# One event list over halves of time for two RWKV layers, and a last attention that makes its scores twice

## The chip, the cores and the metric

The kernel runs on one Trainium2 chip with 8 cores. A core has TensorE (PE, with PEld for its weight loads), VectorE (DVE), ScalarE (ACT), GpSimd (POOL) and SyncE (SP, which here only issues DMAs). The engines run their own instruction streams and meet at semaphores. The metric is the device time of the slowest core in microseconds, as the median of several executions.

## The reference

Four layers run one after another on 4 batch elements of 512 rows and 512 channels. Cut to what matters:

```python
# layer 0: grouped attention, 32 query heads, 8 key heads, head width 16
attn = softmax(einsum('bkgld,bksd->bkgls', q, k) * scale + mask)
x = layernorm(attn_out @ Wo + bo + hidden) * gamma + beta
...
# layers 1 and 2 (RWKV), 32 heads of 16: xa = layernorm(x), sx = shift(xa) - xa
t = tanh((xa + sx * maa_x) @ maa_w1)          # five ranks of 32
xw, xk, xv, xr, xg = xa + sx * (maa + t @ maa_w2)
w = exp(-exp(time_decay + tanh(xw @ decay_w1) @ decay_w2))
r, k, v, g = xr @ Wr.T, xk @ Wk.T, xv @ Wv.T, silu(xg @ Wg.T)
def step(s, inp):                              # over the 512 rows of time
    a = k_l[..., :, None] * v_l[..., None, :]
    out = einsum('bhs,bhst->bht', r_l, faaaa * a + s)
    return a + w_l[..., None] * s, out
x = x + groupnorm(outs) * g @ Wo.T
x = x + sigmoid(xr2 @ fWr.T) * (square(relu(xk2 @ fWk.T)) @ fWv.T)
...
# layer 3: 16 heads of 32, 1024 keys (512 of the context, 512 of x), queries from x
attn = softmax(where(mask, q @ kmat / 32, -inf));  y = attn @ v @ out_w + out_b + x
out = gelu(rmsnorm(y) @ mlp_w1 + mlp_b1) @ mlp_w2 + mlp_b2 + x
```

## The kernel before

Two cores share a batch element. Each computes layers 0 to 2 for all 512 rows (with channels on the 128 partitions in four tiles, or rows on the partitions in four tiles), and layer 3 for its own 256 query rows. The stages run one after another. `nc.all_engine_barrier()` stands between layer 0 and the RWKV layers (L500), and before layer 3 (L1319). All matmuls in fp32 are two instructions.

Layer 0 (`layer0`, L131): SP and ACT issue the loads. `wq`, the query weights, comes as one DMA of ACT (L427), `xT` and the bias `bq` by SP. PE projects a key tile, then the first query tile (L246), and so on. At the end PE multiplies `oT` by Wo for four row tiles (L321), DVE adds the residual and normalises (L330 to L341), POOL adds bias and beta (L483, L492).

The RWKV layers (`rwkv`, L692): `timeline` (L601) joins, for each of the two layers (an "item"), the units of a lead (`lead_units`: LayerNorm, turning to channels, token shift, lora, mixes, first decay, value, key and receptance tiles), a scan (`scan_events`) and a back (`back_units`: W_O, second LayerNorm, the gemms FK, FR, FV). Every engine walks this list and skips what isn't its own. Nothing of one unit group stands beside the next: lead, scan and back follow each other.

In the scan there are 64 recurrence rows in a layer (4 channel tiles times 16). For two rows, PE spreads the values over the partitions (L805, K=32 matmuls in f32r into two PSUM banks, double buffered); DVE multiplies by the key into `rw_kv` (L956, 128x1024) and runs two scans over all 512 columns of time (L962, `tensor_tensor_scan` with decay and `rw_kv` in SBUF); POOL multiplies the states by the receptance (L1235); PE reads four rows by placing matmuls (L816) into bank 4. `GROUP_AT` puts the group steps (bonus, group norm, gate: L826 to L845, L974 to L1001) of a channel tile behind its reads; `beside_units` puts the remaining gemms beside the scan. Gemms (L880, L882) are 128 by 128 by 512, sixteen matmuls a weight, into a ring of three banks (5 to 7) which ACT (L1164) or DVE (L1062, L1066) empties. Weights come by SP into a ring of four 1 MB slots (L776). Mixes: L898, L1048.

Layer 3 (`layer3`, L1323): PE turns latents and queries, projects them (L1508) and the values (L1531). To make fp32 scores from f32r matmuls, each projection is split into a high and a low part (ACT L1793, POOL L1860), stored to DRAM (`k_parts`, `q_parts`) and fetched back by `fetch` (L1464, four DMAs a head) as a stack of 96 rows. Per head and 128 queries PE makes scores (L1564, two of 512 columns), DVE masks and finds the row maximum (L1722), ACT exponentiates (L1806), PE transposes (L1551), DVE and ACT copy (L1704, L1799), and PE multiplies by the values in four column groups (L1577); a fold per four heads (L1585, L1592) adds the parts and applies the denominators. Then W_O (L1610) and the MLP (L1627 to L1640).

## Time and profile before

| what | us |
|---|---|
| median of 3 runs | 1102.31 |
| lowest and highest run | 1098.93, 1122.48 |
| span of the profiled execution (its slowest core, 2) | 1111.2 |
| spans of all cores in it | 1092.2 to 1111.2 |
| busy in it: PE, DVE, POOL, ACT | 899.0, 655.4, 355.9, 348.4 |

The profile is of one execution on core 2. Its span runs from the first to the last instruction; the time of a run is a little more. A share of busy time over the span is an average over stages with different limits, so the views by stage matter most. The granted clock is TensorE's, as a share of its full 2.4 GHz. Busy times of PE are modelled: pipelined matmuls overlap, and the time of a train of them is better read from its length in the timeline.

### The profile page before, as it was taken

How to read it: one execution, taken by the hardware profiler on the slowest of the kernel's cores; microseconds unless marked ns; L12 is line 12 of the kernel's file. 1: busy time of each engine (PE TensorE's matmuls, PEld its weight loads, DVE VectorE, ACT ScalarE, POOL GpSimd, SP SyncE). 2: the span in 40 equal slices, each digit the busy share in tenths (PEclk: the TensorE clock that was granted, in tenths of full speed). 3: DMA queues.
4: the chain of work that ended last, by engine and by line, in shares of the span. 5: the costliest groups of instructions: out<-in, count | busy, mean ns of one | idle time of the engine just before them, and what ended most of it. 6: DMA issues, size and time to landing. Idle time of an engine off the chain costs nothing. (4 is left out here: it accounts for less than half of the span.)

```text
span 1111.2 us, 10205 instructions; the slowest of 8 cores (1092.2 to 1111.2 us)
## 1 busy us (share of the span) xinstructions
PE 899.0 (81%) x3488; PEld 439.2 (40%) x3488; DVE 655.4 (59%) x960; ACT 348.4 (31%) x733; POOL 355.9 (32%) x265
## 2 busy tenths in 40 slices
PE   5889898588878866899998778856779976667898
PEld 2555554233323322444433223312343533334487
DVE  2588886644998898240344998897320425445432
ACT  1598886111113201021122113301020215344342
POOL 0101000343876666021343877665031220000000
PEclk9899999788877865688898877875779887788999
DMA  7470000320000410031210000310101345421121
GB/s 207 94 189 2 1 2 1 101 90 0 1 0 1 151 38 0 1 111 45 69 38 0 1 0 1 114 38 1 38 6 70 129 142 159 136 69 66 61 76 38
DMA packets 19235, 63.49 MB, mean 57 GB/s; under 512 B 3216, under 2 KB 8080, under 8 KB 14480
## 3 DMA queue, kind: packets, MB, share of 16 engines
q1 hardware_dynamic: 18176, 58.90, 17.4%
q10 hardware_dynamic: 1008, 3.95, 1.1%
q8 instruction: 28, 0.46, 0.2%
q14 instruction: 23, 0.19, 0.1%
HBM read 55.11 MB, written 7.73 MB: 57 GB/s over the span
## 5 line engine op out<-in xcount | busy, mean ns | idle before, releaser
L1235 POOL TENSOR_TENSOR rw_S<-rw_S,rw_recept 128x512 f32<-128x512 f32 x128 | 197.8, 1560 | 105.5 <-DVE rw_S L962 95.1
L962 DVE TENSOR_TENSOR_SCAN rw_S<-rw_decay,rw_s,rw_kv 128x512 f32<-128x512 f32 x128 | 202.3, 1610 | 2.3
L882 PE MATMUL psum<-rw_xm,weights 128*128 128x512 f32 x320 | 176.3, 706 | 13.0 <-POOL rw_xm L1275 6.0
L882 PEld LDWEIGHTS psum<-rw_xm,weights 128*128 128x128 f32 x320 | 72.0, 231 | 116.2 <-issue 110.6
L455 ACT ACTIVATE l_p<-l_nz,l_nmax 128x512 f32<-128x512 f32 x128 | 91.4, 717 | 26.8 <-DVE l_nmax L400 26.4
L273 PE MATMUL psum<-ident,l_p 128*128 128x128 f32 x512 | 81.6, 284 | 14.8 <-ACT l_pT L447 13.4
L956 DVE TENSOR_TENSOR rw_kv<-psum,rw_key 128x1024 f32<-128x1024 f32 x64 | 78.2, 1221 | 22.1 <-PE psum L805 19.5
L400 DVE CUSTOM_DVE_ANT_0 l_nz<-psum,l_mask 128x512 f32<-128x512 f32 x128 | 82.9, 684 | 2.9 <-PE psum L282 2.3
L805 PE MATMUL psum<-rw_value_parts,pick 32*128 32x512 f32 x256 | 50.8, 495 | 39.8 <-DVE rw_kv L956 39.8
L273 PEld LDWEIGHTS psum<-ident,l_p 128*128 128x128 f32 x512 | 61.2, 144 | 53.9 <-ACT l_pT L447 32.7
L1722 DVE CUSTOM_DVE_ANT_0 l_nz<-psum,l_mb 128x1024 f32<-128x1024 f32 x32 | 39.0, 1221 | 42.1 <-PE psum L1564 40.4
L1066 DVE TENSOR_TENSOR rw_sx<-psum,rw_sx 128x512 f32<-128x512 f32 x8 | 5.5, 692 | 88.6 <-PE psum L880 88.6
L1048 DVE SCALAR_TENSOR_TENSOR rw_xm<-psum,rw_vec,rw_sx 128x512 f32<-128x512 f32 x40 | 29.8, 746 | 47.2 <-PE psum L898 45.0
L1806 ACT ACTIVATE l_p<-l_nz,l_nmax 128x1024 f32<-128x1024 f32 x32 | 36.8, 1150 | 59.7 <-DVE l_nmax L1722 59.6
L1564 PE MATMUL psum<-l_stack 96*128 96x512 f32 x64 | 27.3, 516 | 32.9 <-DMA l_stack<-q_parts 31.1
L805 PEld LDWEIGHTS psum<-rw_value_parts,pick 32*128 32x128 f32 x256 | 20.9, 206 | 82.8 <-DVE rw_kv L956 57.8
L282 PE MATMUL psum<-l_ks,l_qs 96*128 96x512 bf16 x128 | 50.9, 401 | 2.4 <-DMA l_qs<-q_parts 2.3
L380 DVE COPY l_pT<-psum 128x512 f32<-128x512 f32 x64 | 44.1, 689 | 14.6 <-PE psum L273 14.5
L1275 POOL TENSOR_TENSOR rw_xm<-rw_xm,rw_xa 128x512 f32<-128x512 f32 x32 | 38.7, 1235 | 27.2 <-DVE rw_xm L1048 27.2
L816 PE MATMUL psum<-rw_S,places 128*32 128x512 f32 x256 | 43.7, 762 | 3.3 <-POOL rw_S L1235 3.3
L1551 PE MATMUL psum<-ident,l_p 128*128 128x128 f32 x256 | 42.5, 313 | 3.4 <-ACT l_p L1806 2.6
L1867 POOL TENSOR_TENSOR l_rms<-l_meansq,exponent 128x1 f32<-128x1 f32 x2 | 1.1, 558 | 133.4 <-ACT l_meansq L1827 133.4
(211 smaller groups left out, 1385.0 us busy)
## 6 DMA issues: line engine op xcount, KB each, us to landing
weights<-in_rw_w SPq DMA_DIRECT2D x16, 1024.0 KB, 5.8
k_parts<-l_parts SPq DMA_DIRECT2D x8, 512.0 KB, 5.2
l_stack<-k_parts SPq DMA_DIRECT2D x16, 256.0 KB
l_m<-in_l_m SPq DMA_DIRECT2D x4, 1024.0 KB, 13.5
l_m<-in_l_m SPq DMA_DIRECT2D x8, 512.0 KB, 3.8
weights<-in_l_wk SPq DMA_DIRECT2D x2, 1024.0 KB, 6.3
weights<-in_l_wv SPq DMA_DIRECT2D x2, 1024.0 KB, 5.3
l_stack<-k_parts SPq DMA_DIRECT2D x16, 128.0 KB
```

Source lines behind the costliest of these rows:

```text
L273: mm = pe_.transpose(ps[:, lt * P:(lt + 1) * P], pr[:, n % (3 * LT), s * P:(s + 1) * P], ident[:, :])
L282: pe_.matmul(bank[n % 3], qs[:, head(h), lt * P:(lt + 1) * P], ks[:, head(h) // HEADS_K, :], start=True, stop=True).then_inc(sem["scores_m ...
L380: dve_.tensor_copy(pT[:, k % TURNED, :], bank[3 + place[("turn", k)] % 3]).then_inc(sem["pT_dve"], 1)
L400: dve_.tensor_tensor_reduce(out=nz[:, n % 3, :], in0=bank[n % 3], in1=mask[:, n % LT, :], scale=-1.0, scalar=3.0e38, op0=ALU.add, op1=ALU. ...
L455: act_.activation(pr[:, n % (3 * LT), :], nz[:, n % 3, :], ACT.Exp, scale=-1.0, bias=nmax[:, n:n + 1], accum_out=den[:, n:n + 1]).then_inc ...
L805: mm = pe_.matmul(bank[pair % 2 * 2 + jj % 2], pick[rows, jj // 4, :], value_parts[rows, g % 2, part, :], start=part == 0, stop=part == 1)
L816: mm = pe_.matmul(bank[4][32 * q:32 * q + 32, :], places[:, 24 - 8 * r:56 - 8 * r], S[:, (4 * a + q) % SLOTS, 0:L], start=r == 0, stop=r == 3)
L882: mm = pe_.matmul(ps, weight[:, k, m * P:(m + 1) * P], x[:, k, :], start=k == 0, stop=k == CT - 1)
L956: dve_.tensor_tensor(kvb[:, :, :], psum[:, pair % 2 * 2 * BANK:(pair % 2 + 1) * 2 * BANK].rearrange("p (a l) -> p a l", a=2), key[:, g, :] ...
L962: dve_.tensor_tensor_scan(S[:, T % SLOTS, 1:L + 1], decay_[:, g % DECAYS, :], kvb[:, T % 2, :], s0[:, g, j:j + 1], ALU.mult, ALU.add).then ...
L1235: pool_.tensor_tensor(S[:, T % SLOTS, 0:L], S[:, T % SLOTS, 0:L], recept[:, g, :], ALU.mult).then_inc(sem["rS_ready"], 1)
L1551: mm = pe_.transpose(ps[:, (i * QT + lt) * P:(i * QT + lt + 1) * P], pr[:, (h * QT + lt) % (2 * QT), s * P:(s + 1) * P], ident[:, :])
```

## The change

Layer 0 keeps its attention, but its out-projection and LayerNorm become events of the RWKV list (`out`, `sum`, `shift0`, `pow0`, `gamma`, `beta`; class `Tail` holds their tiles in the memory of `of_context`). The barrier behind layer 0 goes: SP, ACT and POOL wait for `oT_ready` instead. `wq` is loaded in two DMAs, its first 128 columns and the rest.

The RWKV layers are four items, a layer times a half of time (`LC` = 256 columns); the order of the items is layer 1 first half, layer 1 second half, layer 2 first half, layer 2 second half. Each event has an engine and a key, a hand-set number of beats (32 beats an item, two a quad of recurrence rows), and each engine walks its own events in the order of the keys. So the lead of an item stands beside the scan of the item before (`LEAD_START` against 32 beats), and the back of an item beside the scan of the next (`BACK_START`); only the lead of item 0 lies ahead of the scans, and the back of item 3 (and the end of that of item 2) behind them. A quad of four rows is: eight spread matmuls of 256 columns in K=32, one DVE product in place in PSUM (128x1024), four scans of 256 columns that read the product from PSUM, two POOL multiplies of 128x512. The last state column is carried to the other half (`carry`, `s1`). `rw_kv` is gone. Gemms whose moving side is time have 256 columns (R, K, V, G, FK), the others 512 (O, FR, FV and layer 3's LK, LV); a gemm is issued as two events, `begin` and `gemm`. Group steps run on two channel tiles of 256 columns at once. Mixes run in row groups of 32. SP loads the weights in the same ring of four, now for four items.

Layer 3 drops the parts, the DRAM round trip, the transposes of the probabilities and the fold. Per four heads (head r in row group r) PE makes scores in fp32 with K=32 twice: once with queries on the output's partitions, 512 keys at a time, for the row maxima (event `a`; DVE `max`), and once with keys on the output's partitions, 256 queries wide (`keys_scores`), to which a three-row f32r matmul adds mask and maximum; ACT's exponential then writes the transposed probabilities at once. Values are in four column groups, accumulated over all keys (`mix`); denominators come from a matmul with ones over sums that POOL adds. Wo and the first MLP weights are loaded at the start of layer 3.

```diff
                 elif i == 1:
                     pe_.wait_ge(sem["q_loaded"], 3 * 16)
+                elif i == 2:
+                    pe_.wait_ge(sem["q_rest_loaded"], 16)
...
-            for dst, src, signal in ((cT[:, :, :], t["cT"], "k_loaded"), (wq[:, :, :], t["l0_wq"], "q_loaded"),
+            for dst, src, signal in ((cT[:, :, :], t["cT"], "k_loaded"), (wq[:, :, 0:P], t["l0_wq"][:, :, 0:P], "q_loaded"),
+                                     (wq[:, :, P:C], t["l0_wq"][:, :, P:C], "q_rest_loaded"),
                                      (mask[:, :, :], t["mask"], "mask_loaded")):
...
-        nc.all_engine_barrier()
...
+        for engine in (sp_, act_, pool_):
+            engine.wait_ge(late["oT_ready"], CT)
...
+LC = L // 2
+CM = LC // P
+ITEMS = 2 * NL
+QUADS = CT * RS // 4
+DUOS = CT // 2
+BEATS = 2 * QUADS
...
+SCAN_AT = {"spread": -3.592, "first": -5.969, "product": 2.579, "scan": (3.208, 3.491), "rs": (0.734, 1.222),
+           "carry": 0.963, "read": 1.579}
...
+LEAD_START = (-12.491, 20.517, 52.466, 84.475)
+BACK_START = (41.133, 73.143, 121.294, 202.274)
...
+def scan_plan(item):
+
+    at, offset, plan = BEATS * item, SCAN_AT, []
+    for n in range(QUADS):
+        qn, t = item * QUADS + n, at + 2 * n
+        plan += [(t + offset["spread"], "PE", ("spread", qn)), (t + offset["first"], "ACT", ("first", qn)),
+                 (t + offset["product"], "DVE", ("product", qn))]
+        for half in range(2):
+            plan += [(t + offset["scan"][half], "DVE", ("scan", qn, half)), (t + offset["rs"][half], "POOL", ("rs", qn, half))]
+        if item % 2 == 0:
+            plan.append((t + offset["carry"], "ACT", ("carry", qn)))
+        if n % 2:
+            plan.append((t + offset["read"], "PE", ("read", qn // 2)))
+    for d in range(DUOS):
+        for kind, late in GROUP_AT.items():
+            plan.append((at + BEATS // DUOS * d + late, GROUP_ENGINE[kind], (kind, item, d)))
...
+def stage_plan(item):
+
+    at, offset = BEATS * item, STAGE_AT
+    plan = scan_plan(item)
+    for name, w in (("k", W_K), ("v", W_V), ("r", W_R)):
+        plan += gemm_plan(at + offset[name], item, w, 1)
+    plan += [(at + offset["split"], "ACT", ("split", item, 1)), (at + offset["split_low"], "POOL", ("split_low", item, 1))]
+    for u in range(2):
+        plan += gemm_plan(at + offset["g"][u], item, W_G, u)
+    if item in (0, ITEMS - 1):
+        for m in range(LT):
+            plan += gemm_plan(at + offset["lk" if item == 0 else "lv"][m], ITEMS, W_LK if item == 0 else W_LV, m)
+    return plan + lead_plan(item) + back_plan(item)
...
+    plan = tail_plan()
     for item in range(ITEMS):
-        events += lead_units(item) + scan_events(item) + back_units(item)
-    return events
...
+        plan += stage_plan(item)
+    return [(engine, e) for _, _, engine, e in sorted((key, n, engine, e) for n, (key, engine, e) in enumerate(plan))]
...
+                if qn >= 2:
+                    pe_.wait_ge(sem["state_ready"], at("DVE", "scan", qn - 2, 1))
+                elif qn == 0:
+                    pe_.wait_ge(sem["x_moments"], at.latest(*(("DVE", "sum", m) for m in range(LT))))
+                if n % 8 == 0:
+                    pe_.wait_ge(sem["high_ready"], at("ACT", "split", item, n // 8))
+                    pe_.wait_ge(sem["low_ready"], at("POOL", "split_low", item, n // 8))
+                for i in range(2):
+                    for part in range(2):
+                        for b in range(2):
+                            jj = PROCESSED[4 * r + 2 * i + b]
+                            rows = slice(32 * (jj % 4), 32 * (jj % 4) + 32)
+                            mm = pe_.matmul(bank[qn % 2 * 2 + b][:, i * LC:(i + 1) * LC], pick[rows, jj // 4, :],
+                                            value_parts[rows, duo % 2, part, g % 2 * LC:(g % 2 + 1) * LC],
+                                            start=part == 0, stop=part == 1)
                 mm.then_inc(sem["spread_mm"], 1)
...
+            def product(qn):
+                item, n = divmod(qn, QUADS)
+                g = n // 4
+                if n % 8 == 0:
+                    dve_.wait_ge(sem["ring_act"], at("ACT", "evac", item, W_K, n // 8))
+                dve_.wait_ge(sem["spread_mm"], at("PE", "spread", qn))
+                quad = psum[:, qn % 2 * 2 * BANK:(qn % 2 + 1) * 2 * BANK].rearrange("p (a l) -> p a l", a=4)
+                dve_.tensor_tensor(quad, quad, key[item % 2][:, g, :].unsqueeze(1).broadcast_to([P, 4, LC]),
+                                   ALU.mult).then_inc(sem["kv_ready"], 1)
+
+            def scan(qn, half):
+                item, n = divmod(qn, QUADS)
+                g, r = divmod(n, 4)
+                if half == 0:
+                    dve_.wait_ge(sem["kv_ready"], at("DVE", "product", qn))
+                    if n % 8 == 0:
+                        dve_.wait_ge(sem["ring_act"], at("ACT", "decay_exp", item, n // 8))
+                    if qn >= 4:
+                        dve_.wait_ge(sem["read_mm"], at("PE", "read", qn // 2 - 2))
+                        if (qn - 4) // QUADS % 2 == 0:
+                            dve_.wait_ge(sem["carried"], at("ACT", "carry", qn - 4))
+                    if item == 0 and n == 0:
+                        dve_.wait_ge(sem["consts_loaded"], 16 * (NL + 2))
+                    if item % 2:
+                        dve_.wait_ge(sem["carried"], at("ACT", "carry", qn - QUADS))
+                for b in range(2):
+                    i = 2 * half + b
+                    mm = dve_.tensor_tensor_scan(S[:, (4 * qn + i) % SLOTS, 1:LC + 1], decay[item % 2][:, g, :],
+                                                 bank[qn % 2 * 2 + b][:, half * LC:(half + 1) * LC],
+                                                 state(item)[:, g, 4 * r + i:4 * r + i + 1], ALU.mult, ALU.add)
+                mm.then_inc(sem["state_ready"], 1)
...
+                    x = {W_FK: fk, W_K: xm[KEY], W_V: xm[VALUE], W_R: xm[RECEPT], W_G: xm[GATE]}[w]
+                    m = 2 * u + part
+                    for k in range(CT):
+                        mm = pe_.matmul(ps[:, part * LC:(part + 1) * LC], weight[:, k, m * P:(m + 1) * P], x[:, k, :],
+                                        start=k == 0, stop=k == CT - 1)
...
+            def scores(e):
+                ps, (_, g, n) = free_tile(e), e
+                lt, half, r = n // 8, n // 4 % 2, n % 4
+                rows = slice(PD * r, PD * r + PD)
+                pe_.wait_ge(sem["tile_dve"], at("DVE", "take_q", g))
+                if half == 0:
+                    pe_.wait_ge(sem["ck_ready"], at("DVE", "ck", g))
+                    keys = context_keys[rows, g, :]
+                else:
+                    pe_.wait_ge(sem["tile_act"], at("ACT", "take_k", g))
+                    keys = kT[rows, g, :]
+                pe_.matmul(ps, qT[rows, g, lt * P:(lt + 1) * P], keys, start=True, stop=True).then_inc(sem["tile_mm"], 1)
...
+            def keys_scores(g, kp):
+                pe_.wait_ge(sem["rows_ready"], 1)
+                pe_.wait_ge(sem["tile_act"], at("ACT", "row", g))
                 for i in range(2):
...
+                    s = 2 * kp + i
+                    cols = slice(i * LQ, (i + 1) * LQ)
+                    for r in range(4):
+                        rows = slice(PD * r, PD * r + PD)
+                        if i == 0 and (g or kp):
+                            pe_.wait_ge(sem["exp_ready"], n_exp(g, kp, r) - 4)
+                        keys = (context_keys[rows, g, s * P:(s + 1) * P] if s < LT
+                                else kT[rows, g, (s - LT) * P:(s - LT + 1) * P])
+                        pe_.matmul(bank[r][:, cols], keys, qT[rows, g, :], start=True, stop=False)
+                    for r in range(4):
+                        rows = slice(PD * r, PD * r + 3)
+                        mm = pe_.matmul(bank[r][:, cols], key_rows[rows, s * P:(s + 1) * P], top_rows[rows, g % 2, :],
+                                        start=False, stop=True)
+                        if i:
+                            mm.then_inc(sem["b_mm"], 1)
...
+            def mix(g, kp):
+                pe_.wait_ge(sem["exp_ready"], n_exp(g, kp, 3))
+                if kp == 0 and g:
+                    pe_.wait_ge(sem["norm_ready"], at("DVE", "norm", g - 1))
+                for i in range(2):
+                    s = 2 * kp + i
+                    if s >= LT:
+                        pe_.wait_ge(sem["tile_act"], at("ACT", "take_v", s - LT))
+                    for r in range(4):
+                        mm = pe_.matmul(bank[7][PD * r:PD * r + PD, 0:LQ], values(s)[:, g * P + PD * r:g * P + PD * r + PD],
+                                        pT[:, (KP * g + kp) % 3, r, i * LQ:(i + 1) * LQ], start=s == 0, stop=s == KT - 1)
+                mm.then_inc(sem["pv_mm"], 1)
...
-        def fetch(h):
-
-            m, i = h // 4, h % SR
-            if h >= SR:
-                sp_.wait_ge(sem["scores_mm"], (h - SR + 1) * QT)
-            if h % 4 == 0:
-                for n in range(3 * m, 3 * m + 3):
-                    sp_.wait_ge(sem[f"parts_stored{n % 2}"], 16 * (n // 2 + 1))
-            d = slice(h * PD, (h + 1) * PD)
-            q, k = stack[:, i, 0:LQ], stack[:, i, LQ:]
-            for dst, src in ((k[0:PD, :], chip.k3_parts[0, d, :]),
-                             (k[PD:3 * PD, :], chip.k3_parts[:, d, :]),
-                             (q[0:2 * PD, :], chip.q3_parts[:, d, :]),
-                             (q[2 * PD:3 * PD, :], chip.q3_parts[1, d, :])):
-                sp_.dma_start(dst, src).then_inc(sem[f"stacked{i}"], 16)
```

## Rows read from the trace of the kernel before

**Rows 1.** The list of cores: span of each and its mean granted TensorE clock.

```profile
core 2: 1111.2 us, clock 0.842
...
core 5: 1096.8 us, clock 0.864
```

**Rows 2.** Busy time by stage, core 2: stage, length, PE, PEld, DVE, ACT, POOL (instructions), granted clock, DMA share, GB/s.

```profile
39.00:190.00 151.00, 135.50 (x928) 79.02 (x926) 124.91 (x336) 131.10 (x333) 11.95 (x10) 0.97 0.17 44
...
211.00:272.50 61.50, 46.37 (x107) 19.66 (x108) 24.29 (x37) 10.69 (x18) 22.85 (x21) 0.79 0.27 86
272.50:438.40 165.90, 128.73 (x423) 48.92 (x421) 154.55 (x125) 33.90 (x67) 120.27 (x77) 0.75 0.10 32
438.40:454.00 15.60, 8.77 (x28) 4.86 (x29) 3.68 (x9) 2.39 (x6) 2.35 (x2) 0.50 0.00 1
454.00:543.00 89.00, 89.00 (x178) 38.43 (x177) 18.29 (x29) 11.43 (x18) 14.04 (x13) 0.80 0.19 59
543.00:603.50 60.50, 56.74 (x138) 23.20 (x137) 24.20 (x36) 13.91 (x23) 24.09 (x21) 0.93 0.11 35
...
785.00:861.00 76.00, 64.13 (x144) 29.05 (x143) 17.82 (x28) 9.38 (x14) 15.07 (x14) 0.88 0.12 42
861.00:916.00 55.00, 44.89 (x123) 24.22 (x124) 17.93 (x28) 9.77 (x17) 12.57 (x12) 0.88 0.41 136
916.00:1043.00 127.00, 90.80 (x622) 52.28 (x621) 65.65 (x120) 60.50 (x106) 0.73 (x1) 0.84 0.30 95
1043.00:1111.20 68.20, 60.88 (x248) 48.37 (x248) 22.46 (x37) 23.17 (x47) 1.12 (x2) 0.95 0.20 70
```

**Rows 3.** The same view, 470 to 530 us, of core 2, then of core 5.

```profile
470.00:530.00 60.00, 60.00 (x127) 26.29 (x127) 11.67 (x19) 11.43 (x18) 10.25 (x10) 0.81 0.27 85
...
470.00:530.00 60.00, 59.97 (x151) 27.15 (x150) 14.15 (x23) 11.34 (x18) 14.05 (x13) 1.00 0.25 87
```

**Rows 4.** Groups by line: engine, operation, out<-in, shapes, count | busy us, mean ns | idle before, releasers.

```profile
L962 DVE TENSOR_TENSOR_SCAN rw_S<-rw_decay,rw_s,rw_kv 128x512 f32<-128x512 f32 x128 | 202.3, 1610 | 2.3
L1235 POOL TENSOR_TENSOR rw_S<-rw_S,rw_recept 128x512 f32<-128x512 f32 x128 | 197.8, 1560 | 105.5 <-DVE rw_S L962 95.1 <-ACT rw_decay L1195 10.4
...
L400 DVE CUSTOM_DVE_ANT_0 l_nz<-psum,l_mask 128x512 f32<-128x512 f32 x128 | 82.9, 684 | 2.9 <-PE psum L282 2.3 <-ACT l_p L455 0.5
...
L1564 PE MATMUL psum<-l_stack 96*128 96x512 f32 x64 | 27.3, 516 | 32.9 <-DMA l_stack<-q_parts 31.1 <-DVE l_nmax L1722 1.0 <-issue 0.8
```

**Rows 5.** Four lines alone: shortest/median/longest duration in ns, first and last start.

```profile
L962 DVE TENSOR_TENSOR_SCAN rw_S<-rw_decay,rw_s,rw_kv x128: 1251/1344/2223, 273.7 to 767.4; 128x512 f32<-128x512 f32 x128
...
L956 DVE TENSOR_TENSOR rw_kv<-psum,rw_key x64: 1206/1224/1226, 272.5 to 762.6; 128x1024 f32<-128x1024 f32 x64
...
L1040 DVE SCALAR_TENSOR_TENSOR rw_xm<-rw_sx,rw_vec,rw_xa x8: 740/1516/1526, 221.0 to 557.1; 128x512 f32<-128x512 f32 x8
...
L1048 DVE SCALAR_TENSOR_TENSOR rw_xm<-psum,rw_vec,rw_sx x40: 719/750/752, 237.2 to 617.8; 128x512 f32<-128x512 f32 x40
```

**Rows 6.** Timeline of PE: start us, us from first to last, instructions [idle before <-releaser].

```profile
18.89 14.00 PE L246 MATMUL psum<-l_xT,l_wq 128*128 128x512 f32 x32 [2.24 <-DMA l_bq<-in_l_bq]
...
339.72 0.73 PE L805 MATMUL psum<-rw_value_parts,pick 32*128 32x512 f32 x4
...
345.57 1.07 PE L816 MATMUL psum<-rw_S,places 128*32 128x512 f32 x8
...
831.54 13.90 PE L880 MATMUL psum<-weights,rw_xm 128*128 128x512 f32 x32
...
926.35 0.66 PE L1577 MATMUL psum<-l_pT,of_context 128*32 128x256 f32 x8
```

**Rows 7.** The chain that ended last, in order of time: start us, us, what.

```profile
926.17 15.23 DMA l_stack<-q_parts
...
1070.65 3.45 PE psum L1627 x16
```

**Rows 8.** Timeline of DVE around the start of layer 1.

```profile
194.55 0.69 DVE L330 TENSOR_TENSOR rows<-psum,rows 128x512 f32<-128x512 f32 x1 [3.86 <-PE psum L321]
...
272.48 1.23 DVE L956 TENSOR_TENSOR rw_kv<-psum,rw_key 128x1024 f32<-128x1024 f32 x1 [9.74 <-PE psum L805]
```

More of the change, by code:

```diff
@@ L17 @@
 NBANK = 8
-LAG0, LAG3 = 3, 2
+LAG0 = 3
 NCORES = 8
@@ new lines, in norm_plan @@
+def norm_plan(at, where, item, offset):
+    plan = [(at + offset["stats"][m], "DVE", ("stats", where, item, m)) for m in range(CM)]
+    for engine, kind in (("DVE", "aggr"), ("ACT", "shift"), ("POOL", "pow"), ("DVE", "scale"), ("POOL", "column")):
+        plan.append((at + offset[kind], engine, (kind, where, item)))
+    for u in range(2):
+        for engine, kind in (("PE", "turn"), ("ACT", "turned"), ("POOL", "sx")):
+            plan.append((at + offset[kind][u], engine, (kind, where, item, u)))
+    if item % 2 == 0:
+        plan.append((at + offset["save"], "POOL", ("save", where, item)))
+    return plan
@@ L761, in sp, with halves @@
+        def halves(tile):
+            return ring(tile).rearrange("p (a l) -> p a l", a=2)
         def sp():
@@ new lines, in out @@
+            def out(m):
+                for c in range(CT):
+                    mm = pe_.matmul(bank[m], tail.oT[:, c, m * P:(m + 1) * P], tail.wo[:, c, :],
+                                    start=c == 0, stop=c == CT - 1)
+                mm.then_inc(sem["out_mm"], 1)
+            pe_.wait_ge(tail.sem["oT_ready"], CT)
+            pe_.wait_ge(tail.sem["late_loaded"], 5 * 16)
+            for engine, e in events:
+                if engine != "PE":
+                    continue
+                if e[0] == "out":
+                    out(e[1])
+                elif e[0] == "spread":
@@ L1426, in layer3, with tile, n_exp @@
+        takers = [("ACT", "take_lat", c) for c in range(CT)]
+        def tile(e):
+            return bank[4 + at.index[e] % 3]
+        def n_exp(g, kp, r):
+            return 4 * (KP * g + kp) + r + 1
         M2_LAG = 4
```

2042 lines of the change are left out of this document (1060 added, 982 removed).

## The prediction

> **What bounds the kernel now.** I read the spans of the cores first. Core 2, which the profile shows, needed 1111.2 us and core 5 1096.8 [rows 1]. The median of the runs is 1102.31, so the profiled execution lies 0.8% above it, and core 2's surplus is its own. Next I read the busy time of each engine by stage [rows 2]. The reader is to see that the limit changes from stage to stage. In the scan of layer 1 (272.5 to 438.4) DVE is busy 154.6 of 165.9 us while PE has 37 us idle. In the stages around it (lead 1, back 1, lead 2, back 2) PE sets the pace and DVE works 18 to 24 us in each. In the group tail (438.4 to 454) nobody works half the time and the clock is 0.50. Layer 2 repeats the pattern: scan 603.5 to 769.5, tail to 785. So the recurrence is 650 us (211 to 861) in which PE-bound and DVE-bound stages stand one behind the other. In the last attention (916 to 1043) PE is busy 90.8 of 127 us and no engine more. The rows by line name its wait: the scores at L1564 sat 31.1 us for the DMA that brings keys and queries back from DRAM [rows 4], and the chain of waits has transfers of about 15 us there [rows 7]. The MLP is PE-bound and untouched.
>
> The change overlaps the two kinds of stage, and takes the DRAM round trip out of the last attention. I cost it at the full clock and add the clock afterwards.
>
> **Unit prices.** From the timeline of PE [rows 6]: an fp32 matmul of 512 columns is two instructions, 13.90 us for 32, so 0.87 us. From the chain [rows 7], 16 instructions of 256 columns took 3.45, so 0.43 a matmul: two halves cost what one whole did. A spread for two state rows took 0.73; the new one issues eight K=32 matmuls of 256 columns for four rows, and I take 0.9. A read of four rows took 1.07 for 512 columns, so 0.54 for 256.
>
> The product stays a 1024-wide DVE instruction with an input from PSUM: 1.22 [rows 5]. A scan of 256 columns out of PSUM does not exist in the trace. Below, half of the shortest old scan is 0.63; above, half of the mean is 0.80 (median 1.344, up to 2.223) [rows 4, 5]. The old scan reads two SBUF operands and is the one that stretches while POOL's L1235 runs; the product, with one PSUM operand, stays within 1.206 to 1.226 through the same stretch. The new scan is of the product's kind, so I take 0.66.
>
> The rows show the same split elsewhere: L1048 (PSUM operand) takes 719 to 752 ns, L1040 (two SBUF operands) 740 to 1526 [rows 5]. The Trainium skill, in "SBUF — State Buffer", section "Who interferes with whom", says that a DVE instruction with at most one SBUF input does not contend with GpSimd and one with two does; the trace agrees. By this rule the 256 scans cost 0.66 each; without it they would cost 0.80 and the DVE term would be 36 us more over the four items.
>
> **One item (a layer, half the time).** PE: 80 matmuls of 256 columns 34.4, 24 of 512 20.9, 16 spreads 14.4, 16 reads 8.6. Lora, ranks, decay and mixes: lead 2 has 56.7 us of PE at clock 0.93 [rows 2], less about 28 for its seven gemm tiles and transposes, leaves 28.7, at full clock 26.7, for an item half, 13.4. Groups: the tail has 8.8 at clock 0.50, 4.4 at the full one, for a group of one head tile; with its coefficient product 4.65, and an item has two such (two tiles of half the time): 9.3. Transposes 2. Sum 103. DVE: 16 quads of 1.22 + 4 x 0.66 = 3.86 give 61.8. All its other work in a layer is 154.6 less 32 products and 64 scans (39 + 101), plus lead 24.3, tail 3.7, back 18.3, together 61, so 30 an item. Sum 92. POOL (128 instructions of 1.56 [rows 4] become 128 of the same width) stays near 71 and ACT below that: neither binds.
>
> **How they overlap.** The busiest engine filled 0.93 of scan 1 (DVE) and 0.75 of lead 1 (PE) [rows 2]. With two engines nearly level I take the middle, 0.85. The list gives four stretches between the first and last product. Scan 0 has the gemms of item 0, the lead of item 1 and the key gemm of layer 3, but no back: PE 103 - 29 + 14 = 88, DVE 83: 100 us. Scans 1 and 2 each have a back and a lead beside them: PE 103, so 122 each (111 to 137). Scan 3 has no lead: PE 65, DVE 72, at 0.9 80 us.
>
> Ahead of them: PE makes the out-projection as now, but the first half needs only two of its four tiles, whose sums come from 194.55 on [rows 8]; add beta on POOL and the norm starts near 204 rather than at 211. The lead took 61.5 us [rows 2] for 512 columns; half is 31, and I add 6 for the chain of short instructions that does not halve. The first product starts at 241 (was 272.48 [rows 8]). Behind them: the rest of back 2 (FK, FR, FV 21) and 7 of the values hide the last group's 15.6, 28 together; then back 3, half of back 2's 76 [rows 2], 38: 66 us. The end of the recurrence is 241 + 100 + 122 + 122 + 80 + 66 = 731; it was 861.
>
> **Layer 0.** The split of wq gains nothing: the first query tile waited 2.24 us for bq, not for wq [rows 6]; bounds 0 and 2. The barrier's removal is in the 204. SP issues the first weights after oT is ready; the 35 us until the first gemm hide them. Without that cover a weight's transfer would stand in the lead. SP loads 32 weights for the four items where it loaded 16; with about 440 us of PE work in the recurrence some 13 us lie behind each, and the DMA share in scan 1 is 0.10 [rows 2].
>
> **Last attention.** Gone: the round trip, transposes, folds, their copies. Per four heads (a quarter) PE has 16 scores for the maxima (14.0 one after another), 32 again with keys stationary plus 32 three-row matmuls of the spread's kind (13.8, and 3.8 at 0.12, above the 0.09 that half of a spread matmul shows), values 8 x 0.66 = 5.3 [rows 6], denominators half of that, 2.6, maxima spread about 0.6. The first three run on four row groups. If those do not overlap it is 40 us. Reads and values on four column groups do: eight read instructions take 1.07 where 8 x 0.434 would be 3.5, a factor 3.25, which gives 18. The two row groups of the spread show only 0.73 for four. Between, I take 2.2: 22.9, with stalls 24.8. DVE's 16 maxima of 0.684 [rows 4] (11) stay below, as does ACT. The projections ahead of the first exponentials keep most of their PE work (44.9 of 55 us now [rows 2]) without the DMA waits: 43. So 43 + 4 x 24.8 = 142, from 116 to 203; it was 55 + 127 = 182. MLP 68 as now; its weights arrive earlier, hidden either way.
>
> **Sum.** 731 + 142 + 68 = 941. Clock: lead 2, PE 94% busy, ran at 0.93 [rows 2]; 7% of the 206 us of PE in scans 1 and 2 is 14. Outside the span 2, the lowest run (1098.93) over core 5's span. 957 us.
>
> **Rivals.** (a) The clock sinks when all cores are dense. In 470 to 530, PE full, core 2 shows 0.81 and core 5 1.00 [rows 3]; back 1 thus took core 2 89 us. If the new recurrence runs at 0.81 of 2.4 GHz throughout, PE 103 becomes 127, of which the waits hide more (0.9): scans 1 and 2 +19 each, scan 0 +18, tail +11, lead +6: +73, 1030 us. For it: density rises. Against it: 39 to 190 is 90% busy at 0.97, and six of eight cores stayed at full clock. The Trainium skill ("TensorE: Matmul & The Clock Gate", Part 1) says that a die falls to 13/16 once three of its cores run dense matmuls; here two cores show this level and two of the same die do not, so the trace bears it out in part.
> (b) Row groups do not overlap: last attention 203 instead of 142, 1018 us.
> (c) Other side: PE and DVE take turns instead of overlapping. PE's queue is in order, a spread waits behind whatever gemm the list puts ahead, and the scan behind the spread, with two quads of PSUM between. Fully in turn the four stretches are 171 + 195 + 195 + 137 = 698 instead of 424, and the time 1217 us. It is slower by over 2% (1124) from 605 on, two thirds of the way; from 561 to 605 it is within 2%. Against it: scan 1 packs DVE's 154.6 and PE's 128.7 into 165.9.
>
> **How the numbers follow.** Forecast 0.63, (a) 0.18, (b) 0.08, (c) within 2% 0.05 and slower 0.06. So faster 0.89, same 0.05, slower 0.06; 2% is about what a measurement of this kernel can tell from no change. Forecast's own range: at 0.93, last attention 116 and no clock loss, 957 - 27 - 26 - 14 = 890; at 0.75 +47, 1004. To hold 8 in 10 it takes in (a) and (b): 885 to 1040.
>
> **What would show it.** Right: first product near 241 us, products at 1.22 and scans near 0.66 without spread, 424 us from first to last product, DVE over 70% busy there, no DMA in the last attention's chain, 142 us for it. Wrong: scans of 0.8 or more, PE idle on product or scan and DVE idle on spreads in the same stretch (c), a granted clock near 0.81 on most cores (a), or scores' matmuls starting one after another (b).

## The result, and the profile after

The changed kernel takes 962.38 us (median of 4 runs, 948.92 to 975.51); the kernel before took 1104.8 beside it. The ratio is 0.8602, with a 95% interval from 0.8481 to 0.8723. The profiled run took 953.71 us, 952.4 of it span. The forecast was 957. The ratio, here and below, leaves out the executions in which a die was slowed, and the medians do not, so it is not the quotient of the medians.

The list of cores of the changed kernel (span, mean granted clock); it answers to [rows 1]:

```profile
core 1: 921.7 us, clock 0.942
core 2: 948.5 us, clock 0.904
...
core 7: 952.4 us, clock 0.897
```

30.7 us lie between core 1 and core 7, and cores with the lower clock are the longer ones. So I read two cores throughout: core 7, which set the time, and core 1, which kept its clock.

Busy time by stage of the changed kernel, core 7 (columns as in [rows 2]). The stages are: from each item's first product to the next one's (scans 0 to 2), scan 3, the tail to the end of the recurrence, the last attention in two parts, the MLP.

```profile
246.70:350.90 104.20, 98.49 (x516) 62.73 (x517) 80.69 (x120) 25.70 (x74) 60.39 (x53) 0.78 0.14 51
350.90:467.80 116.90, 107.83 (x599) 70.23 (x600) 95.07 (x144) 32.80 (x74) 66.55 (x62) 0.90 0.24 81
467.80:584.90 117.10, 106.84 (x599) 69.53 (x600) 95.49 (x145) 34.15 (x87) 67.48 (x61) 0.91 0.21 73
584.90:669.80 84.90, 75.23 (x445) 50.91 (x446) 79.92 (x112) 25.01 (x60) 46.50 (x42) 0.86 0.18 63
669.80:732.00 62.20, 59.72 (x185) 29.68 (x183) 13.98 (x28) 14.24 (x26) 13.29 (x15) 1.00 0.32 117
732.00:788.00 56.00, 49.37 (x143) 23.47 (x143) 18.34 (x53) 8.90 (x14) 1.15 (x1) 0.91 0.34 108
788.00:876.00 88.00, 80.97 (x891) 47.14 (x890) 46.00 (x119) 37.95 (x75) 36.25 (x8) 0.98 0.01 1
876.00:952.40 76.40, 69.17 (x248) 54.33 (x248) 22.88 (x38) 23.36 (x48) 1.11 (x2) 0.81 0.18 62
```

The same view of core 1, its own stages:

```profile
242.50:333.10 90.60, 82.88 (x516) 54.22 (x516) 80.41 (x119) 25.09 (x73) 59.64 (x53) 0.96 0.16 59
333.10:448.10 115.00, 105.10 (x599) 68.68 (x600) 94.38 (x145) 33.21 (x75) 67.45 (x63) 0.93 0.23 82
448.10:565.40 117.30, 107.02 (x599) 69.63 (x598) 95.43 (x144) 34.02 (x87) 67.38 (x61) 0.91 0.21 72
565.40:649.30 83.90, 71.99 (x445) 49.13 (x446) 79.34 (x112) 24.71 (x60) 46.54 (x42) 0.90 0.18 64
649.30:710.00 60.70, 59.13 (x185) 29.75 (x184) 13.28 (x27) 14.58 (x26) 11.90 (x13) 1.00 0.35 121
710.00:765.00 55.00, 49.35 (x145) 22.99 (x143) 19.13 (x54) 8.79 (x14) 2.52 (x2) 0.94 0.28 110
765.00:853.90 88.90, 80.97 (x891) 47.19 (x890) 46.91 (x118) 37.75 (x74) 36.28 (x8) 0.98 0.01 1
853.90:921.70 67.80, 59.83 (x248) 46.61 (x248) 23.63 (x39) 23.69 (x48) 1.12 (x2) 0.96 0.21 70
```

Three things are to be seen. First, in scans 1 and 2 PE is busy 105 to 108 of 115 to 117 us and DVE 94 to 95 in the same stretch; before, a lead stage had DVE at 24 of 61.5 and a scan had PE at 129 of 166 [rows 2]. Second, the last attention moves nothing by DMA in its second part (share 0.01; it was 0.30), and takes 55 + 88.9 = 143.9 us where 55 + 127 stood. Third, the two cores differ mainly where the clock differs: scan 0 at 0.78 and 0.96 (13.6 us) and the MLP at 0.81 and 0.96 (8.6 us); the first product is 4.2 us apart. Over all eight cores scan 0 took 90.6 to 90.8 us at 0.96, 93.5 at 0.93, and 104.2 and 105.7 at 0.78 and 0.77: the length follows the clock.

Groups by line of the changed kernel, core 7, which answer to [rows 4] (the scan is L1051, POOL's receptance product L1410):

```profile
L1410 POOL TENSOR_TENSOR rw_S<-rw_S,rw_recept 128x512 f32<-128x512 f32 x128 | 152.3, 1205 | 112.9 <-DVE rw_S L1051 87.9
L1051 DVE TENSOR_TENSOR_SCAN rw_S<-rw_decay,rw_s,psum 128x256 f32<-128x256 f32 x256 | 171.8, 729 | 3.3 <-ACT rw_decay L1349 1.6
```

The scan and the product alone, core 7 (shortest/median/longest), as in [rows 5]:

```profile
L1051 DVE TENSOR_TENSOR_SCAN rw_S<-rw_decay,rw_s,psum x256: 714/722/752, 248.0 to 669.1; 128x256 f32<-128x256 f32 x128
```

```profile
L1031 DVE TENSOR_TENSOR psum<-psum,rw_key x64: 1204/1221/1233, 246.7 to 665.9; 128x1024 f32<-128x1024 f32 x64
```

The scan no longer stretches: its longest is 752 ns, where the old one had a median of 1344 and went up to 2223. POOL gained too, 1560 to 1205 ns.

Timelines of core 1: of PE in scan 1 (gemms, a spread, then the read of two quads) and, below, of DVE (four scans in a row).

```profile
378.75 2.97 PE L929 MATMUL psum<-rw_xm,weights 128*128 128x256 f32 x13
...
388.52 0.74 PE L831 MATMUL psum<-rw_value_parts,pick 32*128 32x256 f32 x8
389.19 1.07 PE L845 MATMUL psum<-rw_S,places 128*32 128x256 f32 x16
```

```profile
243.73 2.66 DVE L1051 TENSOR_TENSOR_SCAN rw_S<-rw_decay,rw_s,psum 128x256 f32<-128x256 f32 x4
```

A spread costs 0.74 and the read of a quad 0.54. Four scans end 2.66 us after the first began, 0.665 each, where four single ones of 0.728 would be 2.91: in the trace they overlap at their ends, and the 0.72 of a single one is not its price.

### The profile page after: what moved, and what is told of

Read it like the earlier page. It is cut to its first block and busy times, and to the rows that moved or that the text cites. A ratio compares the mean times of both kernels' runs of the same rounds, so it can differ in the third digit from the quotient of the medians.

```text
span 952.4 us, 13145 instructions; the slowest of 8 cores (921.7 to 952.4 us)
## 1 busy us (share of the span) xinstructions
PE 852.2 (89%) x4768; PEld 525.3 (55%) x4768; DVE 616.3 (65%) x1168; ACT 346.1 (36%) x813; POOL 326.6 (34%) x279
## 5 line engine op out<-in xcount | busy, mean ns | idle before, releaser
L1410 POOL TENSOR_TENSOR rw_S<-rw_S,rw_recept 128x512 f32<-128x512 f32 x128 | 152.3, 1205 | 112.9 <-DVE rw_S L1051 87.9
L1051 DVE TENSOR_TENSOR_SCAN rw_S<-rw_decay,rw_s,psum 128x256 f32<-128x256 f32 x256 | 171.8, 729 | 3.3 <-ACT rw_decay L1349 1.6
L929 PE MATMUL psum<-rw_xm,weights 128*128 128x256 f32 x640 | 167.1, 413 | 2.5 <-DVE rw_xm L1159 2.3
L929 PEld LDWEIGHTS psum<-rw_xm,weights 128*128 128x128 f32 x640 | 126.7, 205 | 39.0 <-issue 14.6
L279 PE MATMUL psum<-ident,l_p 128*128 128x128 f32 x512 | 81.7, 284 | 14.7 <-ACT l_pT L419 13.3
L1031 DVE TENSOR_TENSOR psum<-psum,rw_key 128x1024 f32<-128x1024 f32 x64 | 78.0, 1219 | 13.9 <-PE psum L831 13.9
L1914 DVE CUSTOM_DVE_ANT_0 l_scratch<-psum,l_mb 128x512 f32<-128x512 f32 x64 | 41.9, 688 | 37.7 <-PE psum L1760 37.6
L831 PE MATMUL psum<-rw_value_parts,pick 32*128 32x256 f32 x512 | 52.5, 327 | 1.7 <-DVE rw_S L1051 1.7
L2032 ACT ACTIVATE l_pT<-psum 128x512 f32<-128x512 f32 x64 | 33.0, 602 | 39.8 <-PE psum L1785 39.8
L845 PE MATMUL psum<-rw_S,places 128*32 128x256 f32 x512 | 39.4, 431 | 0.4 <-POOL rw_S L1410 0.4
L419 ACT ACTIVATE l_pT<-psum 128x512 f32<-128x512 f32 x64 | 37.2, 581 | 0.6 <-PE psum L279 0.5
```

Of the source, the lines that this page charges most:

```text
L279: mm = pe_.transpose(ps[:, lt * P:(lt + 1) * P], pr[:, n % (3 * LT), s * P:(s + 1) * P], ident[:, :])
L831: mm = pe_.matmul(bank[qn % 2 * 2 + b][:, i * LC:(i + 1) * LC], pick[rows, jj // 4, :], value_parts[rows, duo % 2, part, g % 2 * LC:(g % 2 ...
L929: mm = pe_.matmul(ps[:, part * LC:(part + 1) * LC], weight[:, k, m * P:(m + 1) * P], x[:, k, :], start=k == 0, stop=k == CT - 1)
L1031: dve_.tensor_tensor(quad, quad, key[item % 2][:, g, :].unsqueeze(1).broadcast_to([P, 4, LC]), ALU.mult).then_inc(sem["kv_ready"], 1)
L1051: mm = dve_.tensor_tensor_scan(S[:, (4 * qn + i) % SLOTS, 1:LC + 1], decay[item % 2][:, g, :], bank[qn % 2 * 2 + b][:, half * LC:(half + 1 ...
L1410: pool_.tensor_tensor(x, x, recept[item % 2][:, g, :].unsqueeze(1).broadcast_to([P, 2, LC]), ALU.mult).then_inc(sem["rS_ready"], 1)
```

## The experiments

Call a kernel's stretch the time from the start of its first product to the end of its last scan: 423.1 us on core 7 after the change, 406.8 on core 1.

**The changed kernel again**, on the chip on which three of the kernels below ran (the spread-out list, the old last layer, and the version meant to beat both). The other four ran on another chip; there the kernel before took 1099.99 us and the version below with `wq` in one DMA, which is otherwise the changed kernel, 963.61.

> The changed kernel as it is, beside the others on the same chip. All theories: 950 to 965 us, first product at 243 to 247 us, 406 to 424 us from the first to the last product, recurrence over near 710 (full clock) to 732 us, last attention over some 144 us later.

Measured: 950.3 us (median of 5, 932.42 to 964.52). The profiled run took 932.42, under the range that I had set; in it all eight cores had spans of 918.9 to 931.1 and clocks of 0.933 to 0.942, first products at 240.7 to 245.8 and stretches of 405 to 411 us. So the 21 us between the two profiled runs go with the clock, as those between core 7 and core 1 above.

**No lead and no back beside a scan.** The event list is spread out; every instruction is kept.

```diff
-LEAD_START = (-12.491, 20.517, 52.466, 84.475)
-BACK_START = (41.133, 73.143, 121.294, 202.274)
+APART = 96
+LEAD_START = tuple(APART * i - 12.491 for i in range(ITEMS))
+BACK_START = (48.0, APART + 48.0, 2 * APART + 48.0, 3 * APART + 106.274)
...
-    at, offset, plan = BEATS * item, SCAN_AT, []
+    at, offset, plan = APART * item, SCAN_AT, []
...
-    phases = [("front", 0), ("front", 1), ("back", 0), ("front", 2), ("back", 1), ("front", 3), ("back", 2), ("back", 3)]
+    phases = [(where, item) for item in range(ITEMS) for where in ("front", "back")]
...
-                if (item, w) == (0, W_O):
+                if (item, w) == (1, W_O):
                     sp_.wait_ge(sem["ring_mm"], at.latest(*lora_reads(1)))
                     load_lora(1)
```

> The changed kernel's own instructions, with the keys spread so that no lead and no back stands beside a scan: lead, scan, group tail, back, one item after the other. Theory (the recurrence gains by overlap): an item takes lead 37 + scan 70 + tail 15 + back 38 = 160 us, less the first lead that is ahead anyway: recurrence over near 245 + 4 x 123 + 3 x 37 = 850 us instead of 710 to 732, whole time 1060 to 1090 us. Rival (the recurrence gains by cheaper instructions, scans out of PSUM, wider POOL work, row groups): under 40 us more than the changed kernel, so below 1000 us.

Measured: 1133.14 us (median of 9), 1.0098 of the kernel before beside it (1.0027 to 1.0169); the forecast was 1060 to 1090. Busy time by stage, core 0, a part's scan with its own back and the next lead behind it:

```profile
243.20:416.00 172.80, 129.30 (x631) 79.84 (x631) 93.35 (x144) 36.04 (x94) 68.88 (x63) 0.82 0.16 55
416.00:583.30 167.30, 118.17 (x599) 75.44 (x600) 92.19 (x145) 31.69 (x72) 66.55 (x61) 0.80 0.16 57
583.30:753.70 170.40, 121.08 (x599) 77.05 (x599) 92.30 (x144) 33.48 (x88) 66.33 (x61) 0.77 0.14 50
753.70:822.20 68.50, 50.49 (x359) 35.00 (x359) 66.65 (x89) 15.61 (x40) 40.68 (x35) 0.87 0.17 62
```

The same 599 instructions of PE and 144 of DVE stand in 167 us instead of 117, and neither engine is full. The stretch is 579 us, 172 above core 1's 407. Without the overlap the whole change, the new last attention with it, is worth nothing: shorter halves alone bring no gain. The loss was larger than expected. PE, idle for 43 to 50 us of each 170, also ran at a lower granted clock (0.77 to 0.82 there). Over the stretch its idle time is 160 us (40 on core 1 of the changed kernel) and its busy time 419 (367), by the four lines above and those of core 1. So by this estimate 120 of the 172 us are lost waits, and at most 52 are the clock's.

**One quad of PSUM ahead instead of two.** A spread waits for the scans of the quad just before it.

```diff
-                if qn >= 2:
-                    pe_.wait_ge(sem["state_ready"], at("DVE", "scan", qn - 2, 1))
+                if qn >= 1:
+                    pe_.wait_ge(sem["state_ready"], at("DVE", "scan", qn - 1, 1))
```

> The changed kernel, each spread waiting for the scans of the quad before instead of the one before that, so that one quad of PSUM is in flight. Theory (the second quad is what lets PE and DVE overlap): each quad shows its spread, 0.74 us, and two semaphore hops, about 1 us, to DVE; where DVE has slack against PE part of it is hidden: the stretch from the first to the last product grows by 25 to 65 us. Rival (the list has enough slack): under 10 us more.

Measured: 1114.19 us (median of 3, 1104.32 to 1151.52), beside 1099.99 for the kernel before. Groups by line within the stretch of core 4 (busy, mean | idle before, releaser):

```profile
L1031 DVE TENSOR_TENSOR psum<-psum,rw_key 128x1024 f32<-128x1024 f32 x64 | 78.4, 1226 | 29.6 <-PE psum L831 29.6
L831 PE MATMUL psum<-rw_value_parts,pick 32*128 32x256 f32 x504 | 57.2, 351 | 122.2 <-DVE rw_S L1051 122.2
```

and the same lines of the changed kernel, core 1:

```profile
L1031 DVE TENSOR_TENSOR psum<-psum,rw_key 128x1024 f32<-128x1024 f32 x64 | 78.0, 1219 | 6.8 <-PE psum L831 6.8
L831 PE MATMUL psum<-rw_value_parts,pick 32*128 32x256 f32 x504 | 48.5, 312 | 0.4 <-DVE rw_S L1051 0.4
```

PE stood 122.2 us at the spread, waiting for a scan, with the gemms behind it in its queue. The stretch is 541.8 us instead of 406.8, 135 more, twice the upper bound of my range. PE is busy for 407 us of it (367 in the changed kernel), at a clock of 0.75 to 0.89, so by this estimate 40 of the 135 go with the clock and 95 are idle time. This is rival (c), made by one missing buffer: its mechanism is real, and the second quad is what keeps it away.

**The product to SBUF, the scan with two SBUF operands again.**

```diff
+        kv = sb("rw_kv", [P, 2, 4, LC])
...
-                dve_.tensor_tensor(quad, quad, key[item % 2][:, g, :].unsqueeze(1).broadcast_to([P, 4, LC]),
+                dve_.tensor_tensor(kv[:, qn % 2, :, :], quad, key[item % 2][:, g, :].unsqueeze(1).broadcast_to([P, 4, LC]),
...
-                                                 bank[qn % 2 * 2 + b][:, half * LC:(half + 1) * LC],
+                                                 kv[:, qn % 2, 2 * b + half, :],
```

> The changed kernel with the product written to SBUF and the scans reading it there (two operands in SBUF, as before the change). Theory (POOL stretches a scan with two SBUF operands): shortest scan 0.65 to 0.68 us, mean 0.80 or more, longest over 1.0, while in the changed kernel all lie at 0.71 to 0.75; DVE some 20 us busier over the four items, the stretch of the products longer by 5 to 20 us. Rival (PSUM is no cheaper): mean below 0.70 and no wide spread, the stretch shorter by up to 10 us.

Measured: 1070.45 us, one run. The scan's line (L1052 here) on core 0 of this kernel, its group by line, and busy time in the four stages of the stretch:

```profile
L1052 DVE TENSOR_TENSOR_SCAN rw_S<-rw_decay,rw_s,rw_kv x256: 715/752/1803, 245.8 to 740.9; 128x256 f32<-128x256 f32 x128
```

```profile
L1052 DVE TENSOR_TENSOR_SCAN rw_S<-rw_decay,rw_s,rw_kv 128x256 f32<-128x256 f32 x256 | 265.1, 1091 | 2.1 <-ACT rw_decay L1350 0.3
```

```profile
240.00:350.40 110.40, 99.86 (x513) 63.60 (x511) 103.32 (x120) 24.88 (x72) 68.23 (x54) 0.79 0.14 48
350.40:490.00 139.60, 129.29 (x601) 82.95 (x602) 117.88 (x145) 33.20 (x75) 76.92 (x63) 0.74 0.20 68
490.00:630.00 140.00, 129.31 (x600) 82.61 (x599) 117.97 (x145) 34.16 (x85) 76.56 (x61) 0.74 0.18 61
630.00:738.00 108.00, 94.23 (x460) 62.04 (x459) 98.16 (x112) 25.16 (x60) 55.75 (x44) 0.67 0.13 49
```

The shortest scan is the same (715 and 714 ns), the mean is 1091 instead of 728: DVE's scans grew by 265.1 - 171.8 = 93 us. From the first scan's start to the last one's it is 495.1 us (245.8 to 740.9), where core 1 of the changed kernel has 243.7 to 648.6, 404.9: 90 more. I had forecast 5 to 20, expecting PE, with more work than DVE, to hide most of it. That the stretch grew by as much as the scans did does not show that they are the whole cause, as the clock fell too, on all eight cores, to 0.74 in scans 1 and 2: in the four stages (498 us) DVE is busy 437 us where core 1 had 350, and PE 453 where core 1 had 367, so either engine alone grew by nearly as much. DVE's own work bounds its part from below: 437 busy us do not fit into 406.8, so some 30 of the 90 at least are the scans'. The other 60 may be the clock's, and why it fell stays open.

**All of the scores' matmuls on one row group.** The keys and queries of every head are read from partitions 0 to 31, so its scores are others, with the same count and shapes.

```diff
-                rows = slice(PD * r, PD * r + PD)
+                rows = slice(0, PD)
...
-                        rows = slice(PD * r, PD * r + 3)
+                        rows = slice(0, 3)
```

> The changed kernel with all K=32 scores of the last attention, and the three-row matmuls, on the first row group of the array (so heads 1 to 3 of each four get head 0's scores: the output is another). Nothing else differs. Theory (the row groups overlap, a factor of 2 to 3): the attention is 50 to 70 us longer, some 205 us from the end of the recurrence. Rival (they do not overlap, or PE is not what bounds): under 10 us longer.

Measured: 1126.5 us, one run. Busy time by stage, core 0: up to the first normalisation, and between it and the next ones.

```profile
768.00:890.50 122.50, 122.50 (x343) 68.42 (x342) 25.17 (x72) 16.73 (x30) 10.68 (x3) 0.58 0.00 0
890.50:962.40 71.90, 71.90 (x230) 40.59 (x229) 13.82 (x38) 8.64 (x17) 8.95 (x3) 0.53 0.00 0
962.40:1012.40 50.00, 50.00 (x208) 32.38 (x207) 6.20 (x17) 9.03 (x18) 9.06 (x3) 0.56 0.00 0
1012.40:1035.60 23.20, 21.33 (x139) 13.97 (x137) 2.18 (x2) 4.91 (x10) 7.36 (x2) 0.63 0.00 1
```

These are 267.6 us for what took core 1 of the changed kernel 88.9, so 179 more where I had forecast 50 to 70. PE is busy without a gap up to 1012.40, and at 0.53 to 0.63 of its clock; the other seven cores show 0.50 to 0.60 in the middle of this stage. Length times clock is 71 + 38 + 28 + 15 = 152 us at the full clock, against 88.9 x 0.98 = 87. So by this estimate 65 us of the loss are matmuls one after another, which is rival (b)'s 61, and the other 114 are the clock.

**The new recurrence with the old last layer.** The functions of the last layer are those of the kernel before.

```diff
-LAG0 = 3
+LAG0, LAG3 = 3, 2
...
+        self.q3_parts = nc.dram_tensor("q3_parts", (2, C, LQ), F32, kind="Internal").ap()
+        self.k3_parts = nc.dram_tensor("k3_parts", (2, C, NK), F32, kind="Internal").ap()
```

> The changed kernel with the last layer of the kernel before (parts through DRAM, scores once, transposes, folds). Theory: the two parts of the gain add up, and the last attention is worth 182 - 143 = 39 us: 990 to 1005 us, with 182 us from the end of the recurrence to the end of the attention. Rival: the gain of the last attention is bound up with the new recurrence (weights there earlier, other clock), and the difference is under 15 us or over 60 us.

Measured: 1006.11 us (median of 4, 980.19 to 1048.47). On core 4 (clock 0.918) the recurrence ends at 708.9 and the W_O product starts at 895.41: 186 us. On core 1 of the changed kernel the same points are 711.65 and 854.91, 143 us. The old wait is there again, in the groups by line of core 4:

```profile
L1858 PE MATMUL psum<-l_stack 96*128 96x512 f32 x64 | 28.1, 530 | 33.2 <-DMA l_stack<-q_parts 31.4 <-DVE rows L2016 1.0 <-issue 0.8
```

The new last attention is worth 43 us, where the prediction had 40. The median is 1 us above the 990 to 1005 that I had expected, but four runs that lie 68 us apart cannot settle a difference of this size; the two times on single cores above can.

**wq in one DMA again.**

```diff
-                elif i == 2:
-                    pe_.wait_ge(sem["q_rest_loaded"], 16)
...
-            for dst, src, signal in ((cT[:, :, :], t["cT"], "k_loaded"), (wq[:, :, 0:P], t["l0_wq"][:, :, 0:P], "q_loaded"),
-                                     (wq[:, :, P:C], t["l0_wq"][:, :, P:C], "q_rest_loaded"),
+            for dst, src, signal in ((cT[:, :, :], t["cT"], "k_loaded"), (wq[:, :, :], t["l0_wq"], "q_loaded"),
```

> The changed kernel with the query weights loaded as one DMA. Theory (the first query tile waits for its bias and xT, not for the weights): PE's first query tile starts within 1 us of the changed kernel's 16.0 us, and the first score with it. Rival (the split is what took the 2.2 us wait away): the first query tile starts 2 to 3 us later, at 18 to 19 us.

Measured: 963.61 us (median of 2). Timeline of PE, core 4, the first query tiles: of the changed kernel, then of this one.

```profile
16.45 7.99 PE L252 MATMUL psum<-l_xT,of_context 128*128 128x512 f32 x18 [0.33 <-DMA l_bq<-in_l_bq]
```

```profile
17.43 7.13 PE L250 MATMUL psum<-l_xT,of_context 128*128 128x512 f32 x16 [0.19 <-DMA l_bq<-in_l_bq]
```

The query tiles start 0.98 us earlier with the split, which is no more than executions differ: on core 4 of the second profile of the changed kernel they start at 14.56, and PE then waits 1.58 us for the rest of `wq`. The scores start at 39.33 and 38.75 us with the split and at 39.24 without it. They wait for a DMA of their own (`q_parts`), and the split is worth nothing here.

**A version meant to beat both**: the half selector and the layer's vectors loaded early, and the last group's denominators made by PE instead of after POOL's sums (4.53 us each, two of them in the chain of the changed kernel).

```diff
+            sp_.dma_start(chip.half[:, :], t["half"].partition_broadcast(P)).then_inc(chip.early["half_loaded"], 16)
+            sp_.dma_start(chip.l3_vec[:, :], t["l3_vec"]).then_inc(chip.early["vec_loaded"], 16)
...
-            if kp in (1, 2):
+            if kp in (1, 2) and g < CT - 1:
                 plan.append((t + off["sum"], "POOL", ("sum", g, kp - 1)))
```

> The changed kernel with two waits of the last attention taken away: the half selector and layer 3's small vectors are loaded ahead of the recurrence, and the denominators of the last four heads come from PE straight from the probabilities, not from POOL's sums. Theory: each wait stands on the chain that ends last, 4 to 5 us (the selector's DMA took 4.93 us behind the barrier) and 3 us (POOL's last sum ends 871.4, the last exponential 868.9), so 6 to 8 us less than the changed kernel in the same call. Rival: PE has as much to do there anyway, and it gains 0 to 2 us.

Measured: 952.26 us (median of 8), 0.8559 of the kernel before (0.8475 to 0.8644); the changed kernel beside it 950.3. The expected 6 to 8 us did not come, and the medians cannot tell 2 us from none. On core 4, at nearly the same mean clock in both (0.940 and 0.938), the recurrence ended 2.4 us later; the first normalisation came 5.0 us earlier all the same, W_O began 2.2 us earlier, and W_O took longer. Timeline of PE there, this kernel and then the changed one:

```profile
856.11 8.83 PE L1855 MATMUL psum<-weights,l_oT 128*128 128x512 f32 x16 [2.93 <-ACT l_oT L2055]
```

```profile
858.27 7.13 PE L1837 MATMUL psum<-weights,l_oT 128*128 128x512 f32 x16 [2.88 <-ACT l_oT L2036]
```

The stages around that product (the clock is the third number from the right), again this kernel and then the changed one:

```profile
855.00:864.00 9.00, 7.89 (x15) 3.42 (x16) 2.37 (x5) 1.43 (x4) 0.56 (x1) 0.81 0.48 175
```

```profile
857.00:865.00 8.00, 6.73 (x16) 2.96 (x16) 2.54 (x5) 1.43 (x4) 0.56 (x1) 1.00 0.57 197
```

The granted clock is 0.81 here and 1.00 there. That clock is not peculiar to this version: on core 1 in the first profile of the changed kernel W_O took 8.83 us as well. So the MLP starts at 868.98 and 869.44. Counted from the end of the recurrence the gain is 7.4 us at the first normalisation, 4.6 at the start of W_O and 2.9 at the MLP. Also a wait moved: with the selector early, DVE waited 5.85 us for the key mask, which was still loaded after the recurrence. What was saved went in part into the next DMA, and most of the rest into the clock: from the first to the second normalisation this version took 25.4 us at 0.87, the changed kernel 22.2 at 1.00. The denominators from PE gained 0.4 us: the last two normalisations end 11.0 us apart, not 11.4.

## Why the prediction held, and which of its steps did not

**First product.** The forecast was 241; it started at 242.5 on core 1 and at 246.7 on core 7. The two-tile start works: the out-projection's first two tiles are normed from 192.79 on, and the second two are taken between the lead's mixes.

**The four stretches.** The forecast was 100, 122, 122 and 80, together 424, and 14 more for the clock: 438. Measured were 104, 117, 117 and 85 (423.1) on core 7, and 91, 115, 117 and 84 (406.8) on core 1. The step that missed is the overlap efficiency: PE is 0.91 to 0.92 busy in scans 1 and 2, not 0.85. (By that 0.85 the 88 us of scan 0 would have given 103.5, not the 100 in the sum.) Scan 3 went the other way: DVE is busy 79 us there, not 72, and fills 0.94 of it. PE's work was set a little too high as well: 105 us at a clock of 0.93 is 98 at the full one, where I had 103. The clock of these scans, 0.90 to 0.93, is near the 0.93 that I took from lead 2.

**How the sum held.** On core 7 the terms miss by +5.7 (first product), -14.9 (stretch with its clock), -3.8 (tail), +2 (last attention), +8.4 (MLP) and -0.7 (outside the span): together -3.3, which is 953.7 instead of 957. So the 957 came out of terms that compensated: a stretch set too long, against stages where the clock took more than I had placed there. That they cancel to 3 us is luck; on core 1, which kept its clock, the same sum would be 33 us too long (957 against 921.7 of span and 2 outside it).

**Prices.** In us, with the forecast in brackets: a scan takes 0.665 (0.66), a product 1.22 (1.22), the read of a quad 0.54 (0.54). A gemm's 13 instructions take 2.97, so 0.46 a matmul at this stage's clock (0.43 at the full one). The spread was set too dear: 0.74, not 0.9, 16 x 0.16 = 2.6 us an item. DVE has 95 an item (92), POOL 67 (71). The choice of 0.66 over 0.80 was worth more than the 36 us that I put on it: with two SBUF operands the scan has a mean of 1.09 beside POOL, above the bound that I drew from half of the old mean, and DVE is busy 93 us longer with its scans. The Trainium skill's rule in "SBUF — State Buffer", "Who interferes with whom", is borne out by this pair of runs: from PSUM 714 to 752 ns, from SBUF 715 to 1803, and the mean of POOL's receptance product goes from 1205 to 1347 as well.

**Tail and end of the recurrence.** The forecast was 66 us, ending at 731; it was 62, ending at 732, on core 7, and 61, ending at 710, on core 1.

**Last attention.** The forecast was 142; it took 144. The total holds and the split does not: I had 43 us of prologue and four quarters of 24.8, so a first normalisation after 68 us. It comes after 89 (711.65 to 800.67 on core 1), since the list makes the scores of later groups ahead (43 of DVE's 64 maxima lie before it), and the next ones follow after 22.2, 20.0 and 11.4. Row groups overlap about as taken, as this line of PE on core 7 shows:

```profile
855.20 0.71 PE L1782 MATMUL psum<-l_qT,of_context 32*128 32x256 f32 x8
```

Eight instructions (four matmuls) of the second scores take 0.71 us there, where four at 0.43 would be 1.72, a factor 2.4; other groups of eight took up to 1.24 with more work between them. Rival (b) was the right size by itself, but its cause would have cost three times as much with the clock.

**MLP and clock.** The MLP took 67.8 us on core 1 (forecast 68) and 76.4 on core 7. Rival (a), 0.81 everywhere, did not come; a clock near it came in one or two stages of some cores, scan 0 and MLP of core 7, the last attention of cores 2 and 3. Core 7 lies 30.7 us above core 1 in all; the forecast had 14 for the clock.

**Rival (c)** has two witnesses. Spread out, the list's stretch is 579; with one quad 542. Both are below the 698 that I worked out for engines fully in turn: neither list is fully in turn, as each scan keeps gemms of its own item beside it. I had placed "within 2%" at 561 to 605. The spread-out list ends there, at 579 and 1133; one quad ends there at 542 already, where my sum would give 1075 and the runs took 1104 to 1152.

## What to carry to other kernels

Where stages with different limits stand in a row, it pays to cut the work into halves and to run one half's stage under the other's (172 us here, up to 52 of them by the clock), while the halves alone are worth nothing; look first for the buffer whose reuse makes an in-order queue wait (one PSUM quad less cost 135 us). Cost the operands' place, not only the width: the same scan has a mean of 0.73 us from PSUM and of 1.09 from SBUF while POOL works. A wait that is removed at the start of a dense stage is worth only what the next transfer and the next engine let through, and a gain of a few us is lost in the clock of the stages behind it; here 7.4 us at the first normalisation were 2.9 at the MLP.
